# Five intermediate vectors of an EM base update are kept in PSUM instead of SBUF

**Profile.** The page is one execution under the profiler, slowest core; times in us unless marked ns, Lnnn a source line. Parts: engine busy times, 40 slices in busy tenths (PEclk is TensorE's granted clock), DMA queues, the critical chain, the costliest instruction groups (busy, mean ns, idle before and its releaser), DMA issues. The chain is left out here.

```text
span 732.2 us, 19101 instructions
## 1 busy us (share of the span) xinstructions
PE 561.1 (77%) x7434; PEld 379.4 (52%) x7434; DVE 574.3 (78%) x1489; ACT 382.3 (52%) x612; POOL 159.4 (22%) x99
## 2 busy tenths in 40 slices
PE   0245576777988888867988679886788989889886
PEld 0145555454665566544665447554555647545443
DVE  5677678978799888967899588985889888975742
ACT  4426436554775467633775168552776343554442
POOL 1400400422033111602033020520216020302220
PEclk9975677898999989997999789997999999999999
DMA  6740640560059004830059001770047103211022
GB/s 239 129 160 2 110 179 4 139 205 1 2 148 261 26 2 145 170 153 2 2 175 275 17 2 45 188 231 4 2 144 165 41 1 98 96 70 59 1 86 87
DMA packets 80258, 70.74 MB, mean 97 GB/s; under 512 B 67616, under 2 KB 67616, under 8 KB 80032
## 3 DMA queue, kind: packets, MB, share of 16 engines
q1 hardware_dynamic: 80160, 69.39, 33.1%
HBM read 35.83 MB, written 16.78 MB: 72 GB/s over the span
## 5 line engine op out<-in xcount | busy, mean ns | idle before, releaser
L410 POOL TENSOR_TENSOR x_l<-x,x_h 128x1024 f16<-128x1024 f32 x32 | 69.3, 2167 | 108.8 <-ACT x_h L541 107.6
L428 POOL TENSOR_TENSOR x_l<-xs,x_h 128x1024 f16<-128x1024 f32 (+1 forms) x32 | 69.7, 2191 | 89.5 <-ACT x_h L528 89.5
L1006 DVE SCALAR_TENSOR_TENSOR pg_l<-ps,pg_h 128x512 f16<-128x512 f32 x64 | 43.7, 684 | 33.7 <-ACT pg_h L481 33.6
L533 ACT ACTIVATE x<-x,gshift,gscale 128x1024 f32<-128x1024 f32 x32 | 39.5, 1234 | 57.1 <-DVE gshift L867 57.1
L481 ACT ACTIVATE pg_h<-ps 128x512 f16<-128x512 f32 x64 | 38.1, 595 | 50.4 <-PE ps L1240 49.3
L1234 PE MATMUL ps<-wpg_h,x_h 128*128 128x256 f16 x256 | 61.5, 279 | 0.0
L1234 PE MATMUL ps<-wpg_l,x_h 128*128 128x256 f16 x256 | 60.9, 277 | 0.0
L1283 PE MATMUL ps<-zz,xt_l 128*128 128x32 f16 x768 | 24.6, 181 | 43.7 <-ACT zz L466 25.8
L1234 PE MATMUL ps<-x_h,a_h 128*128 128x512 f16 x128 | 50.1, 391 | 6.5 <-DVE a_h L1029 5.9
L446 ACT ACTIVATE rec_h<-ps 128x512 f16<-128x512 f32 x64 | 35.6, 592 | 32.9 <-PE ps L1376 32.9
L1234 PE MATMUL ps<-rec_h,w2t_h 128*128 128x512 f16 x128 | 51.7, 404 | 1.1 <-DVE x L998 0.6
(11 more groups left out here) (225 smaller groups left out, 1625.1 us busy)
## 6 DMA issues: line engine op xcount, KB each, us to landing
image<-x_dram SPq DMA_DIRECT2D x16, 1024.0 KB, 7.1
xres<-x_dram SPq DMA_DIRECT2D x16, 1024.0 KB, 7.2
out_dram<-pack SPq DMA_DIRECT2D x16, 512.0 KB, 6.5
out_dram<-ob SPq DMA_DIRECT2D x16, 512.0 KB, 3.6
pack<-pack_dram SPq DMA_DIRECT2D x1, 1280.0 KB, 11.7
pack<-pack_dram SPq DMA_DIRECT2D x1, 939.0 KB, 5.0
xt_h<-x_h SPq DMA_TRANSPOSE x16, 4.5
xt_l<-x_l SPq DMA_TRANSPOSE x16, 5.0
```

The costliest lines, as they stand in the source:

```text
L410: nc.gpsimd.tensor_tensor(x1l[:, i, ct, :], x1[:, i, ct, :], x1h[:, i, ct, :], ALU.subtract).then_inc(pool_gn2.sem, 1)
L428: nc.gpsimd.tensor_tensor(xl[:, k, 0:n], xs[:, k, 0:n], xh[:, k, 0:n], ALU.subtract).then_inc(pool_gn1.sem, 1)
L533: nc.scalar.activation(x1[:, i, ct, :], x1[:, i, ct, :], ACT.Identity, bias=gshift2[:, ct:ct + 1], scale=gscale2[:, ct:ct + 1]).then_inc(a ...
L1006: nc.vector.scalar_tensor_tensor(pl[:, 2 * j:2 * j + 2, :].rearrange("p t c -> p (t c)"), ps[:, 4 + j % 2, :], S_PHI / (S_XN * S_W), ph[:, ...
```

**Old kernel.**

| what | value |
| --- | --- |
| median of 3 runs | 734.68 us (734.52 to 735.05) |
| the profiled execution | 734.04 us, its span 732.2 us |
| TensorE matmul busy | 561.1 us (77%) |
| VectorE busy | 574.3 us (78%) |
| ScalarE busy | 382.3 us (52%) |
| GpSimd busy | 159.4 us (22%) |
| v_h (L930), 24 times | min 291, median 293, max 1818 ns |
| vf (L931), 24 times | min 278, median 284, max 2204 ns |
| m high part (L960), 24 times | min 291, median 293, max 2232 ns |
| mf (L963), 24 times | min 278, median 285, max 2219 ns |
| m low part (L966), 24 times | min 291, median 292, max 2108 ns |
| mean of those five (L930, L931, L960, L963, L966) | 663, 363, 517, 526, 743 ns |

**Task.**

```python
def _l2norm(a, axis):
    return a / (EPS + jnp.linalg.norm(a, axis=axis, keepdims=True))
x = einsum('oc,bchw->bohw', conv1_w, gn(x)) + conv1_b      # first block
xf = x.reshape(b, c, n); x_t = xf.transpose(0, 2, 1)       # n = 1024
m = mu                                                     # c x 32 bases
for _ in range(3):
    z = softmax(matmul(x_t, m), axis=2)
    z_ = z / (EPS + z.sum(axis=1, keepdims=True))
    m = _l2norm(matmul(xf, z_), axis=1)
rec = relu(matmul(m, z.transpose(0, 2, 1)))
x = x_in + batch_norm(conv2_w @ rec)
# second block: gn(x) -> phi, g, theta; (theta phi / N) g, 1x1 convolution w,
# batch norm, residual add
```

**Change tried.** The sum of v's halves (vsum), the full-precision v (vf), the reciprocal norm (iden) and the full-precision base (mf) are written to and read from columns 64 to 511 of PSUM bank 0. For vsum and vf this is done in all three rounds, for iden and mf in rounds 0 and 1; in round 2 the next pair's logits already occupy the bank, and the SBUF buffers stay. Operations, their order and their waits are as before. The other operands (imass, u, the float16 halves) stay in SBUF.

```diff
--- before.py
+++ after.py
@@ -167,7 +167,6 @@
         lg, ex, prob = (sb(i, [P, PAIR, NT, K]) for i in ("lg", "ex", "prob"))
         zz = sb("zz", [P, PAIR, NT, 4, K], F16)
         mass, imass, ratio = (sb(i, [P, K2]) for i in ("mass", "imass", "ratio"))
-        vsum, vf = (sb(i, [P, CT, K2]) for i in ("vsum", "vf"))
         vh, vl = (sb(f"v_{i}", [P, CT, K2], F16) for i in "hl")
         u, usq, mf = (sb(i, [P, CT, K2]) for i in ("u", "usq", "mf"))
         tiny = sb("tiny", [P, 1])
@@ -201,6 +200,9 @@
 
         logits = ps[:, 0, :].rearrange("p (i t k) -> p i t k", i=PAIR, k=K)
         mass_ps = ps[:, 0, 0:K2]
+
+        iden_ps = ps[:, 0, K2:2 * K2]
+        vsum_ps, vf_ps, m_ps = (ps[:, 0, a:a + CT * K2].rearrange("p (c k) -> p c k", c=CT) for a in (128, 256, 384))
         v_ps = ps[:, 1, 0:2 * CT * K2].rearrange("p (c i q k) -> p c i q k", c=CT, i=PAIR, q=2)
         mp_ps = ps[:, 1, 0:CT * K2].rearrange("p (c k) -> p c k", c=CT)
         bm_ps = ps[:, 1, CT * K2:CT * K2 + K2]
@@ -923,14 +925,14 @@
             def mean_v(e, r):
 
                 dve.wait_ge(*pe_em(e, f"v{r}"))
-                nc.vector.tensor_reduce(vsum[:, :, :].rearrange("p c (i k) -> p (c i) k", i=PAIR),
+                nc.vector.tensor_reduce(vsum_ps.rearrange("p c (i k) -> p (c i) k", i=PAIR),
                                         v_ps.rearrange("p c i q k -> p (c i) k q"), AX_X, ALU.add).then_inc(vec_em.sem, 1)
                 dve.wait_ge(*vec_em(e, f"vsum{r}"))
                 per_mass = imass[:, :].unsqueeze(1).to_broadcast([P, CT, K2])
-                nc.vector.tensor_tensor(vh[:, :, :], vsum[:, :, :], per_mass, ALU.mult).then_inc(vec_em.sem, 1)
-                nc.vector.tensor_tensor(vf[:, :, :], vsum[:, :, :], per_mass, ALU.mult).then_inc(vec_em.sem, 1)
+                nc.vector.tensor_tensor(vh[:, :, :], vsum_ps, per_mass, ALU.mult).then_inc(vec_em.sem, 1)
+                nc.vector.tensor_tensor(vf_ps, vsum_ps, per_mass, ALU.mult).then_inc(vec_em.sem, 1)
                 dve.wait_ge(*vec_em(e, f"v{r}"))
-                nc.vector.tensor_tensor(vl[:, :, :], vf[:, :, :], vh[:, :, :], ALU.subtract).then_inc(vec_em.sem, 1)
+                nc.vector.tensor_tensor(vl[:, :, :], vf_ps, vh[:, :, :], ALU.subtract).then_inc(vec_em.sem, 1)
 
             def square_u(e, r):
 
@@ -953,17 +955,20 @@
                 nc.vector.tensor_scalar(den[:, :], norm[:, :], -0.5 / S_M, L2_EPS * S_W * S_V / S_M,
                                         ALU.mult, ALU.add).then_inc(vec_em.sem, 1)
                 dve.wait_ge(*vec_em(e, f"den{r}"))
-                nc.vector.reciprocal(iden[:, :], den[:, :]).then_inc(vec_em.sem, 1)
+                early = r < ROUNDS - 1
+                inverse = iden_ps if early else iden[:, :]
+                m_full = m_ps if early else mf[:, :, :]
+                nc.vector.reciprocal(inverse, den[:, :]).then_inc(vec_em.sem, 1)
 
                 dve.wait_ge(*vec_em(e, f"iden{r}"))
                 by_image = "p c (i k) -> p c i k"
                 nc.vector.tensor_tensor(m4[:, :, :, 0, :], u[:, :, :].rearrange(by_image, i=PAIR),
-                                        iden[:, :].rearrange("p (i k) -> p i k", i=PAIR).unsqueeze(1).to_broadcast([P, CT, PAIR, K]),
+                                        inverse.rearrange("p (i k) -> p i k", i=PAIR).unsqueeze(1).to_broadcast([P, CT, PAIR, K]),
                                         ALU.mult).then_inc(vec_em.sem, 1)
-                nc.vector.tensor_tensor(mf[:, :, :], u[:, :, :], iden[:, :].unsqueeze(1).to_broadcast([P, CT, K2]),
+                nc.vector.tensor_tensor(m_full, u[:, :, :], inverse.unsqueeze(1).to_broadcast([P, CT, K2]),
                                         ALU.mult).then_inc(vec_em.sem, 1)
                 dve.wait_ge(*vec_em(e, f"m{r}"))
-                nc.vector.tensor_tensor(m4[:, :, :, 2, :], mf[:, :, :].rearrange(by_image, i=PAIR), m4[:, :, :, 0, :],
+                nc.vector.tensor_tensor(m4[:, :, :, 2, :], m_full.rearrange(by_image, i=PAIR), m4[:, :, :, 0, :],
                                         ALU.subtract).then_inc(vec_em.sem, 1)
 
             def next_bases(e, r):
```

**Estimate beforehand.** The prediction took the rounds as a chain across engines, with neither TensorE (77% busy) nor VectorE (78%) full. Of 33 us of VectorE stalls removed, about 80%, 26 us, would come back, giving 708.5 us, range 700 to 718 us.

**After the run.** Run time went down by 4.6%.

The changed kernel takes 701.07 us (median of 4 runs, 698.91 to 703.65) against 734.60 us (4 runs, 733.93 to 735.05) before: a ratio of 0.9543, with a 95% interval of 0.9512 to 0.9574, or 33.5 us less. Four vectors moved (vsum, vf, iden and mf), not the five of the title; the five operations of the forecast are v_h, vf and the high part, full-precision form (mf) and low part of m.

What follows compares the result with a forecast made beforehand.

Steps and rivals of the forecast that it cites:

- the share that comes back: Over the whole kernel, about 80% of the removed stalls, 26 us, shortens the time; other in-order work takes some.
- The stall and its cause: In rounds 0 and 2, GpSimd subtractions lock VectorE operations with all inputs in SBUF; a PSUM input avoids it.
- The durations without a stall: VectorE's short operations on v and m: their durations without a stall stay about as they are.
- The sum of stalls: A slot loses 3.75 us in round 0 and 1.52 in round 2; 32 us over six slots, 33 by means and medians.
- The rival: Products' remaining SBUF input still brings the stall; PSUM writes add 0.05 us to 160 operations: 743 us; chance of slower 0.03.

**Why the prediction was right, but for the share that comes back.**

The measured cause: VectorE's short operations on v and m no longer wait for running GpSimd subtractions, and TensorE waits far less for their results. Over the whole kernel the two products of v lose 24 x (0.371 + 0.073) = 10.7 us and the three operations of m about 22 us, 2.6 us of new stalls come up elsewhere, VectorE's busy time falls by 30.6 us, TensorE's waits for results of v and m fall from 40.6 to 9.3 us, and the kernel becomes 33.5 us shorter, 734.6 to 701.07 us. With GpSimd's subtractions cut from 1,024 columns to 16 after the first pass, the same change is worth 4.2 us (666.17 to 661.99 us), 3.7 of them stalls under the subtractions that kept their length.

**The stall and its cause: right for these operations, too wide as a rule.** The forecast read from two timelines that the scaled mass, with a PSUM source, took 0.22 us under a running GpSimd subtraction while the same kind of operation with an SBUF source took 1.29, and took this for a lock that holds every VectorE operation with its inputs all in SBUF. Every product and subtraction of v and m that the change gave a PSUM input now takes 0.29 us under a subtraction of GpSimd, and ratio (the scaling of the reciprocal mass, left in SBUF) is still held, 1.28 us. One operation between the two that the forecast compared does not fit: the reciprocal of the mass, also from SBUF, is never held, 0.55 us in all 24 instances. The Trainium skill, "SBUF — State Buffer", section "Who interferes with whom", has the rule: a VectorE instruction with two SBUF inputs contends with a GpSimd instruction that reads SBUF, and the one that comes second waits to its end. For the operations with two inputs the runs agree: with only the output of the product that makes the full-precision base in PSUM its mean stayed at 654 ns, and with only the reciprocal norm there the two products that read it took 287 and 280 ns.

**The durations without a stall: right.** Operations reading PSUM take 286 to 292 ns where they took 284 to 293. Writing PSUM costs a few ns: the sum of v's halves 427 for 418 ns, the reciprocal 561 for 553, vf 290 for 284. The feared 0.05 us was several times too large.

**The sum of stalls: right.** 33 us were forecast from means and medians, 5.3 us a slot; the five groups lost 32.7 us, and with the new stalls VectorE's busy time fell by 5.5 and 5.1 us in two slots and by 30.6 us in all.

**The share that comes back: wrong, and the term of the sum that missed.** The forecast let only 80% of the stalls, 26 us, shorten the kernel, for other in-order work, base updates of round 2 and stalls that stay; measured are 33.5 us, all of it. No row stood behind the 80%. The stalls that stay stand in both kernels and take nothing from the difference, the updates of round 2 had hardly any stall to lose (left in SBUF, none of their three operations takes over 0.3 us in the changed kernel), and new stalls take 2.6 us. Other in-order work did not hold back the rest: TensorE stood idle for 3.75 us in front of the low part of m, and with the change this wait is gone. That 701.07 us still fell 1 us inside the range of 700 to 718 us is owed to the width of the range; the point was 7.4 us off. In seven kernels the fall of the time follows the fall of VectorE's busy time:

| what differs from the kernel before | VectorE busy, us less | time, us less |
| --- | --- | --- |
| v's vectors in PSUM | 7.5 | 6.4 |
| full-precision base as output in PSUM | 10.9 | 12.4 |
| reciprocal norm in PSUM | 13.7 | 17.8 |
| both of m in PSUM | 22.6 | 25.4 |
| all (the change) | 30.6 | 33.5 |
| short subtractions | 66.8 | 68.3 |
| the change and short subtractions | 70.3 | 72.5 |

Busy times are those of one profiled execution, times are medians. What goes beyond one to one, 1.5 to 4.1 us in six of the seven (the seventh falls 1.1 us short), is not settled. TensorE's clock may be a part: the changed kernel took 703.65 us at a mean granted clock of 0.905 (as a share of full speed), 702.05 at 0.912, 700.09 at 0.924 and 698.91 at 0.928. The kernel before had 0.893 to 0.918 in 14 later executions, of 732.96 to 736.61 us. No run isolated it.

**The rival: fell.** That the SBUF input left in each product would bring the stall back, 743 us, is excluded by the kernel with the reciprocal norm alone in PSUM: each of its two products has one input left in SBUF, none of their instances in rounds 0 and 1 takes over 0.29 us, and the kernel took 717.26 us. The 8 us in it for writing PSUM (0.05 us for each of 160 operations) were too high as well: of the 160 operations that touch the moved vectors only 80 write one.

**What to carry to other kernels.**

Where a short VectorE operation has a mean far above its median and its long instances end with a GpSimd instruction, look at where its inputs lie. One input of a two-input operation in a free part of a PSUM bank took away the stall here, at a few ns for the write, and what counts is the input, not the output. Such stalls sat here on a chain from engine to engine on which the next engine was seen idle, and all of them came back, so a discount needs a row of its own; and look for the next operation with SBUF inputs that moves under the GpSimd instruction in their place.

**What the runs showed of the hardware.**

A float32 product of 128 columns takes about the same time with one input in PSUM as with both in SBUF (v_h 292 and 293 ns, the high part of m 287 and 293). The Trainium skill, "VectorE: DVE Perf Modes", section "The TRN2 errata — SBUF-src ops pay a fixed extra latency per instruction", lists 62 cycles more for a PSUM source; by that each read would have cost some 65 ns more, an estimate. The runs do not show it, and the measurement decides.

The reciprocal of the mass has its single input in SBUF and yet runs in 0.55 us, its median, under a running subtraction (362.00 us, with the subtractions from 361.42 to 365.91), while the scaling just behind it (ratio), also with a single input in SBUF, is held to 1.28 us. So the number of SBUF inputs does not by itself tell which operations are held.

Cutting GpSimd's subtractions in the kernel before gave 68.3 us, twice what the change gave, and in the changed kernel it gave a further 39.1 us (701.07 to 661.99). So more than half of the time that VectorE lost to GpSimd is still in the changed kernel: in prob (the softmax's product, mean 684 ns, median 424), ratio, bias, gscale and the two halves of the second block's matrix (a_h and a_l).
